# Local attention: halves swapped by transfers, masks as factors, one exponential for both heads

**Profile.** How to read it: one execution, slowest core, us unless ns; L and a number is a source line. 1 busy time by engine, 2 the same in 40 slices (tenths; PEclk the granted TensorE clock), 3 DMA queues, 4 the chain that set the end, 5 groups by cost and what they waited for, 6 DMA issues and landing times.

```text
span 1993.6 us, 31488 instructions; the slowest of 8 cores (1980.9 to 1993.6 us)
## 1 busy us (share of the span) xinstructions
PE 1847.3 (93%) x10112; PEld 832.6 (42%) x10112; DVE 1141.7 (57%) x1713; ACT 942.3 (47%) x1694; POOL 430.0 (22%) x425
## 2 busy tenths in 40 slices
PE   3899999979998899999999898999899999999998
PEld 2244343433444344444444443444344444444443
DVE  6577676656667745666666636766773222232555
ACT  4756556458898532311333235999852121200222
POOL 3232323400003402444444520000530000010000
PEclk9799999988999999999999998999999999999999
DMA  8911111351001043343543261000103212260534
GB/s 216 165 46 62 40 54 48 74 116 22 1 2 33 12 105 70 75 90 66 111 90 81 51 110 25 12 1 1 33 12 54 43 32 43 32 102 8 162 137 159
DMA packets 108766, 129.28 MB, mean 65 GB/s; under 512 B 58848, under 2 KB 76896, under 8 KB 108608
## 3 DMA queue, kind: packets, MB, share of 16 engines
q0 software_dynamic: 31280, 70.53, 20.2%
q1 hardware_dynamic: 76512, 53.60, 9.1%
q10 hardware_dynamic: 816, 3.15, 0.5%
HBM read 155.62 MB, written 29.56 MB: 93 GB/s over the span
## 4 chain that ended last, share of the span: by engine, by line
PE 75%; ACT 7%; issue 6%; DVE 5%; POOL 3%; DMA 2%; SPq 1%; ACTq 0%; DVEq 0%; POOLq 0%
PE ps L2137 29%; PE ps L2331 6%; PE pw L1451 5%; PE ps L2395 4%; PE pw L2331 4%; PE pw L930 4%; PE ps L1494 3%; PE pw L2419 3%; PE pw L906 3%; PE pw L1513 3%; PE pw L1447 2%; PE ps L1499 2%; PE pw L1524 1%; ACT arena L741 1%; ACT arena L1646 1%
## 5 line engine op out<-in xcount | busy, mean ns | idle before, releaser
L2137 PE MATMUL ps<-arena 128*128 128x512 bf16 x2688 | 598.0, 380 | 3.3 <-DMA arena<-w1p 1.9
L2137 PEld LDWEIGHTS ps<-arena 128*128 128x128 bf16 x2688 | 256.6, 97 | 315.1 <-issue 9.2
L2152 ACT ACTIVATE arena<-ps,arena 128x512 bf16<-128x512 f32 x168 | 115.3, 688 | 429.0 <-PE ps L2137 428.9
L2168 DVE SCALAR_TENSOR_TENSOR arena<-ps,arena 128x512 bf16<-128x512 f32 x168 | 125.8, 749 | 313.1 <-ACT arena L2152 313.1
L1646 ACT ACTIVATE arena<-ps,arena 128x512 bf16<-128x512 f32 (+1 forms) x448 | 204.5, 528 | 7.9 <-PE ps L1499 6.1
L2331 PE MATMUL ps<-arena 128*128 128x512 bf16 x672 | 155.3, 385 | 3.2 <-DVE arena L2166 3.2
L2106 POOL DMA_DIRECT2D arena<-w1p x44 | 24.5, 557 | 547.7 <-PE ps L2137 309.5
L1451 PE MATMUL pw<-arena 128*128 128x512 bf16 x512 | 129.4, 398 | 5.9 <-ACT arena L1593 4.0
L930 PE MATMUL pw<-arena 128*128 128x512 bf16 x512 | 124.3, 396 | 10.2 <-DVE arena L650 8.4
L906 PE MATMUL pw<-arena 128*128 128x512 bf16 x512 | 117.5, 383 | 0.6 <-DVE arena L629 0.6
L1756 DVE TENSOR_TENSOR arena<-arena 32x512 bf16<-32x512 bf16 x256 | 106.6, 417 | 5.5 <-DVE arena L1766 0.5
(11 more groups left out here) (190 smaller groups left out, 2825.3 us busy)
## 6 DMA issues: line engine op xcount, KB each, us to landing
arena<-w1p POOLq DMA_DIRECT2D x42, 512.0 KB, 5.4
arena<-w2p POOLq DMA_DIRECT2D x32, 352.0 KB, 6.2
arena<-x POOLq DMA_DIRECT2D x16, 512.0 KB, 4.3
out<-arena SPq DMA_DIRECT2D x16, 512.0 KB, 2.6
arena<-wqkv POOLq DMA_DIRECT2D x16, 384.0 KB, 15.4
arena<-x SPq DMA_DIRECT2D x5, 1024.0 KB, 14.2
kk_d<-arena SPq DMA_DIRECT2D x32, 128.0 KB, 1.8
rq_d<-arena SPq DMA_DIRECT2D x32, 128.0 KB, 1.8
```

The source lines that it names most:

```text
L2137: i = e.e.matmul(m.pb[2 * (n % 2) + a], y.w1[p % 4][:, k * 256 + a * 128:k * 256 + a * 128 + 128], m.xn_at(k, t * 512, 512), start=(k == 0 ...
L2152: e.e.activation(y.ggb[n % 2], m.pb[2 * (n % 2) + 1], AF.Gelu, bias=y.b1v[:, 2 * p + 1:2 * p + 2]).then_inc(s("g_gg"), 1)
L2168: e.e.scalar_tensor_tensor(y.h4[p][:, t * 512:(t + 1) * 512], m.pb[2 * (n % 2)], y.b1v[:, 2 * p:2 * p + 1], y.ggb[n % 2], ALU.add, ALU.mul ...
```

**Starting point.**

| what | value |
|---|---|
| time, median of 3 runs | 1990.84 us (1986.84 to 1991.89) |
| profiled execution | 1995.11 us, span of its slowest core 1993.6 us |
| TensorE busy over the span | 1847.3 us (93%) |
| VectorE busy over the span | 1141.7 us (57%) |
| ScalarE busy over the span | 942.3 us (47%) |
| GpSimd busy over the span | 430.0 us (22%) |
| projections, k and v (L1451), first to last start | 417.7 to 1388.7 us |
| mask matmuls (L1499), 448 of them | 229 ns median, from 445.5 to 1433.0 us |
| norm of k, Ln and Exp of 128x8 (L1631, L1633) | 269 and 209 ns |
| squares of k summed, 32 shown of 128x2 (L1476) | 164 ns each |

**Reference program.**

```python
qkv = shift_token(x) @ wqkv            # 1024 -> 3 * 512, 8 heads of 64
q = l2norm(q) * qs
k = l2norm(k) * ksc
q = q * cos * scale + rotate_half(q) * sin * scale
k = k * cos / scale + rotate_half(k) * sin / scale
# windows of 512 queries, each against its own and the previous window of keys
sim = 8.0 * (bq @ bk.T)
sim = where((i < j) | (i > j + 512) | (j == -1), -max, sim)
out = softmax(sim) @ bv
x = x + out @ wo                       # then layer norm and feed-forward
```

**Change tried.**

- The halves of q and k are swapped by four transfers of 32 partitions each (issued by SyncE), and one multiply of 128 partitions by the sine table follows; the sine tables and scales are stored with swapped halves.
- Scores are no longer masked by matmuls. Blocks are taken in another order, so that the two masked 128-column pieces of a pair of blocks lie side by side, and VectorE multiplies them, for both heads at once, by a mask of 1 and 0 after the exponential. The values matmuls wait for the last mask.
- The score banks of two heads are one tile, and one exponential reads both, with the constant scale 8.
- k is normed like q: squares summed over a head by one matmul with a block matrix, Ln and Exp over 128x512, and a multiply into the rotated k.
- The first window's squares of k move from ScalarE to VectorE, and the first four score steps move among its projections.
- The pieces of the layer norm that VectorE does in the last four iterations are cut finer and put in four places of an iteration, not two.
- The semaphores of the statistics ahead of the attention are counted on one counter, not two.

The diff, cut to its core:

```diff
-        self.ps = [es.enter_context(nc.psum_tensor(f"ps{i}", [128, 512], F32)).ap() for i in range(4)]
+        self.pq = [es.enter_context(nc.psum_tensor(f"pq{i}", [128, 1024], F32)).ap() for i in range(2)]
+        self.ps = [q[:, 512 * i:512 * i + 512] for q in self.pq for i in range(2)]
...
-    return (3, 4, 2, 5, 1, 6, 0, 7) if w else (4, 5, 6, 7)
+    return (3, 7, 2, 6, 1, 5, 0, 4) if w else (4, 5, 6, 7)
...
+    t.matmul(square_bank(m, what, w), m.blk, m.lay[l].sq["qk".index(what)], start=True, stop=True).then_inc(s("a_ss"), 1)
...
     kf = m.lay[l].ak[(w if kt >= 4 else w - 1) % 2]
+    e.wait_ge(s("a_exp"), score_no(g) // 2 + j - 1)
     for hh in range(2):
         r0 = 64 * hh
-        e.wait_ge(s("a_exp"), score_no(g) + 2 * j + hh - 3)
         t.matmul(m.pb[S_BANK + 2 * (j % 2) + hh][:, 0:n],
                  kf[r0:r0 + 64, ic * 512 + (kt % 4) * 128:ic * 512 + (kt % 4 + 1) * 128],
-                 m.lay[l].aq[r0:r0 + 64, ic * 512 + tq0:ic * 512 + tq0 + n], start=True, stop=False)
-    for hh in range(2):
-        c = 0 if kt >= 4 else n - 128
-        t.matmul(m.pb[S_BANK + 2 * (j % 2) + hh][:, c:c + 128], m.identb,
-                 m.masks[:, 128 * (kt // 4):128 * (kt // 4) + 128], start=False, stop=True).then_inc(s("a_sm"), 1)
+                 m.lay[l].aq[r0:r0 + 64, ic * 512 + tq0:ic * 512 + tq0 + n], start=True, stop=True).then_inc(s("a_sm"), 1)
...
-    e.wait_ge(s("a_exp"), score_no(g + 1) - 1 + hh)
+    e.wait_ge(s("a_msk"), mask_no(g + 1))
+    if w == 0 and ic == 0:
+        e.wait_ge(s("a_rk"), 2 * (16 * l + 3) + 1)
...
+        if ic >= 3:
+            pe_scores(e, m, s, l, 0, 0, 2 * ic - 6)
         if ic < 4:
             pe_front(e, m, s, l, "v", 0, ic)
-    for j in range(4):
-        pe_scores(e, m, s, l, 0, 0, j)
...
-def act_square_qk(e, m, s, l, what, ic):
+def act_square_q(e, m, s, l, ic):
...
+    rk = k_norm(m, l, w)
+    sc.activation(rk, square_bank(m, "k", w), AF.Ln, bias=m.cc[1e-30]).then_inc(s("a_rk"), 1)
     e.wait_ge(s("a_rk"), 2 * g + 1)
-    sc.activation(m.lay[l].rkt, m.lay[l].rkt, AF.Exp, scale=-0.5).then_inc(s("a_rk"), 1)
+    sc.activation(rk, rk, AF.Exp, scale=-0.5).then_inc(s("a_rk"), 1)
...
+def both_heads(m, l, g):
+
+    b = g % 2
+    y = m.lay[l]
+    return y.at_all[:, 5120 * b:5120 * (b + 1)].rearrange("p (h c) -> p h c", h=2)
 
 
 def act_scores(e, m, s, l, w, ic, j):
     g = 16 * l + 4 * w + ic
-    kt = order(w)[j]
-    tq0, n, o = block(kt)
-    wk = w if kt >= 4 else w - 1
-    e.wait_ge(s("a_rks"), g + 1)
-    for hh in range(2):
-        e.wait_ge(s("a_sm"), score_no(g) + 2 * j + hh + 1)
-        e.wait_ge(s("a_avm"), 2 * (g - 2) + hh + 1)
-        c = ((wk % 2) * 4 + ic) * 8 + 2 * (kt % 4) + hh
-        e.e.activation(m.lay[l].at[g % 2][hh][:, o:o + n], m.pb[S_BANK + 2 * (j % 2) + hh][:, 0:n], AF.Exp,
-                       scale=m.lay[l].rk8[:, c:c + 1]).then_inc(s("a_exp"), 1)
+    tq0, n, o = block(order(w)[j])
+    e.wait_ge(s("a_sm"), score_no(g) + 2 * j + 2)
+    e.wait_ge(s("a_avm"), 2 * (g - 2) + 2)
+    if g % 16 == 1:
+        e.wait_ge(s("a_kf"), 16 * l + 4)
+    e.e.activation(both_heads(m, l, g)[:, :, o:o + n], m.pq[j % 2].rearrange("p (h t) -> p h t", h=2)[:, :, 0:n], AF.Exp,
+                   scale=8.0).then_inc(s("a_exp"), 1)
...
+def sync_swap(e, m, s, l, what, w, ic):
+
+    g = 16 * l + 4 * w + ic
+    j = 0 if what == "q" else 1
+    x = (m.lay[l].qb, m.lay[l].kb)[j]
+    if g == 0:
+        for b in range(2):
+            e.wait_ge(s(f"p1_vst{b}"), 16 * 2 * NT)
+    e.wait_ge(s("a_" + what + "b"), g + 1)
+    e.wait_ge(s("a_" + what + "f"), g)
+    for r in range(0, 128, 32):
+        x0 = r + 32 if r % 64 == 0 else r - 32
+        e.e.dma_start(out=m.lay[l].t1[j][r:r + 32, :], in_=x[x0:x0 + 32, :]).then_inc(s("a_sw" + what), 16)
+
+
+def sync_attn(e, m, s, l):
+    for i in range(16):
+        for what in "qk":
+            sync_swap(e, m, s, l, what, i // 4, i % 4)
...
+def dve_square(e, m, s, l, what, w, ic):
     g = 16 * l + 4 * w + ic
     j = 0 if what == "q" else 1
     x = (m.lay[l].qb, m.lay[l].kb)[j]
     e.wait_ge(s("a_" + what + "b"), g + 1)
-    if w:
-        e.wait_ge(s("a_ss"), 2 * (g - 1) + j + 1)
-        v.tensor_tensor(m.lay[l].sq[j], x, x, ALU.mult).then_inc(s("a_sq"), 1)
-    e.wait_ge(s("a_tab"), 4 * (4 * l + w + 1))
-    e.wait_ge(s("a_qf" if j == 0 else "a_kf"), g)
-    v.tensor_tensor(m.lay[l].t1[j], x, m.lay[l].rope[w % 2][:, 1024 * j:1024 * j + 512], ALU.mult).then_inc(s("a_t1"), 1)
-
-
-def dve_sin(e, m, s, l, what, w, ic):
...
-    for r in range(0, 128, 32):
-        x0 = r + 32 if r % 64 == 0 else r - 32
-        i = e.e.tensor_tensor(m.lay[l].t2[r:r + 32, :], x[x0:x0 + 32, :],
-                              m.lay[l].rope[w % 2][x0:x0 + 32, 1024 * j + 512:1024 * j + 1024], ALU.mult)
-    i.then_inc(s("a_t2"), 1)
...
+    e.wait_ge(s("a_sw" + what), 64 * (g + 1))
+    x = m.lay[l].t1[j]
+    e.e.tensor_tensor(x, x, m.lay[l].rope[w % 2][:, 1024 * j + 512:1024 * j + 1024], ALU.mult).then_inc(s("a_rot"), 1)
...
+def dve_sum(e, m, s, l, what, w, ic):
+    g = 16 * l + 4 * w + ic
+    x = m.lay[l].t1[0 if what == "q" else 1]
+    e.wait_ge(s("a_rot"), rot_no(g, what, "sin"))
+    e.e.tensor_tensor(x, x, m.lay[l].t2, ALU.add).then_inc(s("a_rot"), 1)
...
+    e.e.scalar_tensor_tensor(m.lay[l].ak[w % 2][:, ic * 512:(ic + 1) * 512], k_norm(m, l, w), 1e12, m.lay[l].t1[1],
+                             ALU.min, ALU.mult).then_inc(s("a_kf"), 1)
+
+
+def dve_mask(e, m, s, l, w, ic, p):
+
+
     g = 16 * l + 4 * w + ic
-    c = ((w % 2) * 4 + ic) * 8
-    e.wait_ge(s("a_rk"), 2 * g + 2)
-    e.wait_ge(s("a_exp"), score_no(g - 3) if g >= 3 else 0)
-    e.e.tensor_scalar(m.lay[l].rk8[:, c:c + 8], m.lay[l].rkt, 1e12, 8.0, ALU.min, ALU.mult).then_inc(s("a_rks"), 1)
+    e.wait_ge(s("a_exp"), score_no(g) // 2 + 2 * p + 2)
+    a = both_heads(m, l, g)
+    if w:
+        a = a[:, :, 768 * (3 - p):768 * (3 - p) + 256]
+        mask = m.masks.unsqueeze(1).broadcast_to([128, 2, 256])
+        e.e.tensor_tensor(a, a, mask, ALU.mult).then_inc(s("a_msk"), 1)
+    else:
+        at, c = ((0, 128), (1024, 640))[p]
+        a = a[:, :, at:at + 1536].rearrange("p h (b c) -> p h b c", b=2)[:, :, :, c:c + 128]
+        mask = m.masks[:, 128:256].unsqueeze(1).unsqueeze(1).broadcast_to([128, 2, 2, 128])
+        e.e.tensor_tensor(a, a, mask, ALU.mult).then_inc(s("a_msk"), 1)
...
         if front and ic == 0:
             dve_rope(e, m, s, l, w + 1)
         if front:
+            dve_square(e, m, s, l, "q", w + 1, ic)
+        mask()
+        dve_div(e, m, s, l, w, ic, 0)
+        ln_early()
+        if front:
+            dve_square(e, m, s, l, "k", w + 1, ic)
             dve_cos(e, m, s, l, "q", w + 1, ic)
             dve_sin(e, m, s, l, "q", w + 1, ic)
-        dve_div(e, m, s, l, w, ic, 0)
-        if front:
-            dve_q_sum(e, m, s, l, w + 1, ic)
-            dve_cos(e, m, s, l, "k", w + 1, ic)
+            dve_sum(e, m, s, l, "q", w + 1, ic)
         if wo:
             dve_residual(e, m, s, l, w - 1, 2 * ic)
-        if i >= 12:
-            dve_ln_early(e, m, s, l, LN_EARLY[i - 12][0])
+        mask()
+        ln_early()
         if front:
+            dve_cos(e, m, s, l, "k", w + 1, ic)
             dve_sin(e, m, s, l, "k", w + 1, ic)
-            dve_k_end(e, m, s, l, w + 1, ic)
+            dve_sum(e, m, s, l, "k", w + 1, ic)
             dve_q_end(e, m, s, l, w + 1, ic)
         dve_div(e, m, s, l, w, ic, 1)
-        if front:
-            dve_k_scale(e, m, s, l, w + 1, ic)
+        mask()
+        ln_early()
         if wo:
             dve_residual(e, m, s, l, w - 1, 2 * ic + 1)
-        if i >= 12:
-            dve_ln_early(e, m, s, l, LN_EARLY[i - 12][1])
-
-
-
+        if front:
+            dve_k_end(e, m, s, l, w + 1, ic)
+        mask()
+        while early:
+            ln_early()
...
 LN_EARLY = (
-    ((("sq", 0, 0, 4),), (("sq", 0, 4, 8), ("sq", 1, 0, 2))),
-    ((("var", 0), ("sq", 1, 2, 5)), (("sq", 1, 5, 8), ("apply", 0, 0, 2))),
-    ((("var", 1), ("apply", 0, 2, 4)), (("apply", 0, 4, 8),)),
-    ((("apply", 1, 0, 2),), ()),
+    ((("sq", 0, 0, 2),), (("sq", 0, 2, 4),), (("sq", 0, 4, 6),), (("sq", 0, 6, 8), ("sq", 1, 0, 2))),
+    ((("var", 0), ("sq", 1, 2, 4)), (("sq", 1, 4, 6),), (("sq", 1, 6, 8),), (("apply", 0, 0, 2),)),
+    ((("var", 1), ("apply", 0, 2, 3)), (("apply", 0, 3, 5),), (("apply", 0, 5, 6),), (("apply", 0, 6, 8),)),
+    ((("apply", 1, 0, 2),),),
 )
...
+    sync_attn(e, m, s, 0)
     sync_p2(e, m, s)
+    sync_attn(e, m, s, 1)
...
-    out["masks"] = np.where(np.concatenate([r[None, :] <= r[:, None], r[None, :] >= r[:, None]], axis=1), 0.0, -1e30).astype(np.float32)
+    out["masks"] = np.where(np.concatenate([r[None, :] <= r[:, None], r[None, :] >= r[:, None]], axis=1), 1.0, 0.0).astype(np.float32)
```

More of the change, by code:

```diff
@@ L202, in __init__ @@
         y.of = [at[:, 4 * 2560 + b * 2048:4 * 2560 + (b + 1) * 2048] for b in range(2)]
+        y.at_all = at
         vt2 = m.b(16 * 192)
```

(98 more changed lines are left out.)

49 lines of the change are left out of this document (20 added, 29 removed).

**After the run.** Slower: a run takes 0.73% more time than it did.

The changed kernel takes 2004.22 us (2003.21 to 2005.81, 4 runs) where the kernel before takes 1990.18 us: a ratio of 1.0073, 95% interval 1.0056 to 1.0091. It is slower by 14 us; 1956 us were forecast. The profiled execution took 2005.81 us, its slowest core 2004.2 us. Executions in which the cores of a die show a lower granted clock and a longer time are left out of all times and ratios here.

What follows compares the result with a forecast made beforehand. TensorE was taken to set the pace, with ScalarE close behind. 31 us from 24 iterations and about 4 us from the first windows' 8 made 1991 - 35 = 1956 us, range 1932 to 1984.

Steps and rivals of the forecast that it cites:

- the other two terms: Both layers: 1.3 us over 24 iterations, 31 us, and about 4 us for the 8 iterations of the first windows.
- The swaps move little, and the rotated q and k are needed a window later.: Swap transfers of q and k: little moved beside a DMA share of 0.03, results needed a window later; no time charged.
- TensorE sets the pace, and eight mask pairs of 0.22 us less make an iteration up to 1.76 us shorter; 1.3 us of it are kept.: Middle of an attention layer: TensorE could go to about 12.3 us; an iteration of 14.00 us was expected at 12.7.
- ScalarE falls from 12.6 to about 11.5 us an iteration.: Attention iterations: joined exponentials save 1.9 us, norming k costs 0.84 us more; with its gaps ScalarE hardly goes below 12.
- joining two heads: Exponentials on ScalarE: saves the fixed part, about a quarter of a microsecond, eight times, 1.9 us an iteration.
- VectorE, forecast near 8.5 us: Attention iterations: VectorE, at 9.0 us, drops 2.5 us of quarter multiplies and gains four mask multiplies of about 0.42 us.
- VectorE strictly in order holds the masks back: Masks behind multiplies delay values matmuls some 2 us; 0.5 us net loss in 32 iterations gives 2007 us; chance slower 0.10.

**Why the prediction was wrong.**

The forecast was 1956 us (1932 to 1984), 35 us faster: 31 us from the 24 long iterations of the two layers (windows 1 to 3), 4 us from the 8 iterations of the first windows, and nothing gained or lost while the first window is projected. By medians over the cores of the profiled executions, the first 16 of the long iterations gave 11.3 us, the last 8 lost 1.7, those of the first windows lost 5.8, and the first window's projections, up to the first values matmul, lost 13.7. The last of these made the kernel slower. Without it the kernel takes 0.9992 of 1990 us, some 1989 us, which is still outside the range: the other two terms, above all the long iterations, failed as well.

*The swaps move little, and the rotated q and k are needed a window later.* This step failed, and it is the main cause of the measured outcome; it is also why the forecast had no term for the first window's projections. It holds from the second window's projections on in so far as a swap on VectorE is worse there (with all swaps on VectorE the kernel took 1.0113 of the time before). For the first window there is no window before: its own projections feed the first scores, and each reuses the buffers of the one before. There the swap is a ring of up to eight issues of mostly 0.5 to 0.6 us, a landing of 1.85 us, a multiply and a copy, and TensorE worked 18 of 28 us. With the first window's swap alone put back on VectorE the kernel took 0.9992 (0.9981 to 1.0003) of the time before instead of 1.0073, so the whole loss was gone. From the first projection of v to the first values matmul it needed 34.3 and 34.1 us in the two layers, 43.2 and 37.2 with the transfers, 33.2 and 33.5 before. With k's first swaps issued by GpSimd and q's by SyncE the step from the third to the fourth projection of v took 8.1 us in the second layer, against 8.8 with all issues on SyncE and 7.4 with the swap on VectorE: the serial issue is at least half of what the transfers cost there.

The DMA share of 0.03 that the step leaned on was read from the middle of the layer. At the layer's start it is another: 0.95 in the changed kernel from 427 to 437 us, with a load of 1 MB and one of 512 KB under way, and the last of the first swaps of 32 KB needed 9.24 us to land, where 1.85 is usual. The first layer lost 10.0 us there and the second, with a share of 0.11, only 3.7. The cores bear it out: where the first swap landed 6.2, 6.6, 7.6 and 11.1 us after its last issue began, the stretch from the first projection of v to the first values matmul took 42.3, 42.5, 43.9 and 47.4 us. That the large loads delay the swaps was not tried by moving them. The page "DMA: Bandwidth & Descriptors" of the Trainium skill, section "Issuing engines are not separate DMA queues", says that transfers started by different engines run on the same 16 DMA engines, and that several issuers save only the time of issue. The trace agrees: with k's swaps issued by GpSimd a landing still took 12.16 us in the first layer, and the second layer's step became 0.7 us shorter. The same page, in "Anatomy of one DMA — SWDGE (gpsimd) path", gives a transfer started by GpSimd a fixed part of about 2.0 us, mostly for its completion; the 1.85 us of a 32 KB transfer here, issued by SyncE, are close to it.

*TensorE sets the pace, and eight mask pairs of 0.22 us less make an iteration up to 1.76 us shorter; 1.3 us of it are kept.* This step failed too. (The row that it read as the projection of q is that of v; the 14.00 us between two of them stand.) The size of the load was right, its worth was not. With the masks put back as matmuls the kernel took 1.0056 of the time before, with the masks as factors 1.0073: no difference that these runs can tell. In the long iterations 13.43 us became 13.14, so 0.29 us are kept, because the values matmuls now wait for exponential, mask multiply and two hops between engines; in the chain of waits what holds TensorE from 524.17 to 528.93 us is work of ScalarE and VectorE, the mask multiply last. In the last window the masks as factors cost 3.2 and 1.8 us; no projections fill the wait there, which is a reading of the order of the work and was not tried. The forecast allowed the wait 0.4 us an iteration on top of TensorE's 12.3. Over six whole iterations TensorE is busy for 12.2 us of each, close to the 12.3, but idle for 0.9, where it was idle for 0.3 before; a ring of waits through three engines is longer than the load of each of them. The other 0.57 us between 14.00 and 13.43 do not come from the masks but from the rest of the change; which part was not isolated.

*ScalarE falls from 12.6 to about 11.5 us an iteration.* Over six whole iterations it fell from 12.8 to 11.6 us, close to the forecast, but by luck: joining two heads was to save 1.9 us of it. With one exponential for each head again, and the scale still constant, ScalarE had 12.1 us, so joining saved 0.5; the rest, and 0.84 us more for the norm of k, were paid by the constant scale, which the forecast left out: 594 ns for 512 columns of one head instead of 697. That run moved the time of the kernel only from 0.9992 to 1.0008, within the intervals. VectorE, forecast near 8.5 us, had 53.12 / 6 = 8.9.

*VectorE strictly in order holds the masks back*, the forecast's way to the other side, at 2007 us. The time lies close to it, the reason is another: the first window's projections, where the loss sits, hold no mask. The mechanism itself is real where VectorE has more to do: with all swaps on VectorE an iteration took 14.25 us and the kernel 1.0113.

Without the loss in the first projections the rest of the change is worth nothing measurable. In the kernel with the first window's swap on VectorE the eight middle iterations gain 5.4 and 5.8 us in the two layers; the four iterations of the first window give back 2.3 and 3.6 us, the last window with the start of the feed-forward part 1.9 and 0.0, and the first projections 1.1 and 0.6. What makes the first window's iterations longer was not isolated: they are about as long with the masks as matmuls (47.9 and 47.7 us against 46.5 and 47.9), and longer with all swaps on VectorE (50.6 and 49.9). That leaves the norm of k over 512 columns, the new order of the waits, what the transfers cost there, or their sum. The finer layer norm pieces were not tried alone either.

**What to carry to other kernels.**

A hop to another engine or a transfer is free only where its result is needed late; look for the place where the pipeline fills or drains, and price the hop there, as a ring of issue, landing and reuse of buffers. Here that ring made a step 8.8 us, where the swap on VectorE made it 7.4. Take the DMA share from that place too, not from the steady state. Where two engines are both near their bound, taking work from one by a hop through a third buys the difference to the longest ring, which here was 0.3 of 1.76 us. When several parts of an instruction change at once, as here the number of heads and the scale, price each of them.

**What was not expected of the hardware.**

An exponential whose scale is a constant took 594, 376 and 303 ns for 512, 256 and 128 columns of one head; with a scale per partition, in the kernel before, it took 697, 466 and 360. Reading two PSUM banks in one exponential cost nothing beyond its columns: 589 ns for two pieces of 256, and 1010 ns for 1024, where the straight line through 376 and 594 gives 1030. The mask multiply, whose mask is read twice through a broadcast, took 424 ns for 128x512, no more than one without a broadcast. A transfer of 32 partitions within SBUF took 1.9 us in the median over the 256 of the kernel, but 6.4 us over nine issued while two loads of 1 MB and 512 KB were under way.
